# First output projection begun in the last head-pair step, its row norm by halves, cross keys and values ahead of their norm, cross probabilities left unnormalised

## What was changed

TensorE's matmuls of the first output projection are put in another order (by head pair, then by tile; into banks 2 and 3) and begun between the last step's transposes. VectorE's norm is split into `norm_stats` and `norm_apply` per half, with the clips of the weight tiles between them; the scales of those tiles are worked out ahead of the last copy of the attention output. The context's split moves ahead of the rounding on ScalarE and ahead of the scaling on GpSimd. The gate's high and low weights lie side by side, so that one matmul multiplies by both. The cross keys and values are projected ahead of the third norm's transposes. The cross probabilities are turned as the exponential leaves them; the residual multiplies by the reciprocal sum times the gate, and the bias is added to x by GpSimd.

```diff
 # GpSimd
+            pool.wait_ge(s["ctx_hi"], 1)
+            nc.gpsimd.tensor_tensor(cl[:], cT[:], ch[:].bitcast(F32), ALU.subtract).then_inc(s["ctx_lo"], 1)
+            rstd(1, halves=(0,))
             for g in range(8, 20):
                 dequant(st, qs, g, (s["q_clip"], g + 1), s["q_deq"])
-            rstd(1)
-            pool.wait_ge(s["ctx_hi"], 1)
-            nc.gpsimd.tensor_tensor(cl[:], cT[:], ch[:].bitcast(F32), ALU.subtract).then_inc(s["ctx_lo"], 1)
+            rstd(1, halves=(1,))
             pool.wait_ge(s["w_act"], 2)
+            pool.wait_ge(s["xl_ready"], 4)
...
+            nc.gpsimd.tensor_scalar(x_bias[:], biases[:, 1, :], tg[:, 1:2], None, ALU.mult).then_inc(s["x_bias"], 1)
             rstd(2)
-            for c in range(2):
-                normalise(2 * HP0, c, 4, P)
+            pool.wait_ge(s["nrm_ready"], 6)
+            pool.wait_ge(s["x_bias"], 1)
+            nc.gpsimd.tensor_tensor(x_tok[:], x_tok[:], x_bias[:].unsqueeze(1).to_broadcast([P, NT, D]),
+                                    ALU.add).then_inc(s["x_biased"], 1)
 # ScalarE
             attT_copies(HP0 - 1)
+            nc.scalar.activation(ch[:], cT[:], ACT.Copy).then_inc(s["ctx_hi"], 1)
...
-            rounds(st, qs, 0, 20, s["q_round"])
-            nc.scalar.activation(ch[:], cT[:], ACT.Copy).then_inc(s["ctx_hi"], 1)
+            rounds(st, qs, 0, 16, s["q_round"])
+            turn_hi(1, halves=(0,))
+            rounds(st, qs, 16, 20, s["q_round"])
...
-            turn_hi(1)
+            turn_hi(1, halves=(1,))
 # TensorE, first stretch
+            def output_steps(c, a, b):
+                for n in range(a, b):
+                    j, t = n // 4 - 1, n % 4
+                    out = ps[:, 2 + c, P * t:P * t + P]
+                    if j < 0:
+                        ins = T.matmul(out, ident, y_bias[:], start=(t == 0), stop=False, skip_group_check=True)
+                    else:
+                        o = 512 * c + P * t
+                        ins = T.matmul(out, big[:, j, o:o + P], wo0[:, j, :], start=False, stop=(j == 7),
+                                       skip_group_check=True)
+                if b == 36:
+                    ins.then_inc(s["y_ready"], 1)
             pair_step(HP0 - 1, LAST)
-            turn_probs(HP0 - 1)
+            output_steps(0, 0, 16)
+            turn_probs(HP0 - 1, (0,))
+            output_steps(0, 16, 18)
+            turn_probs(HP0 - 1, (1,))
+            output_steps(0, 18, 21)
             values0(HP0 - 1, 1)
-            for c in range(2):
-                output_projection(wo0, c, y_bias[:])
+            output_steps(0, 21, 32)
+            output_steps(0, 32, 36)
+            output_steps(1, 0, 24)
+            turn_norm(1, (0,))
+            output_steps(1, 24, 36)
...
-            turn_norm(1)
+            gate_logits(0, 0)
+            turn_norm(1, (1,))
-            gate_logits(0)
             gate_up(0, 0, 0, True)
+            gate_logits(0, 1)
             gate_up(0, 0, 1, True)
 # gate_logits(k, c), per tile t: two matmuls in place of mm3
+                    T.matmul(ps[:, LOGITS_BANK[k], o:o + 2 * E], xh[:, P * t:P * t + P], wg[:, w:w + 2 * E],
+                             start=True, stop=False, skip_group_check=True)
+                    ins = T.matmul(ps[:, LOGITS_BANK[k], o:o + E], xl[:, P * t:P * t + P], wg[:, w:w + E],
+                                   start=False, stop=True, skip_group_check=True)
 # VectorE, first stretch
+            quant_scales(qs, 0, 20, s["q_stats"], 8, lambda: V.tensor_copy(wsc[:], qs["scale"][:, 0:8]))
             (copy of the last attention output)
-            quant_scales(qs, 0, 20, s["q_stats"], 8, lambda: V.tensor_copy(wsc[:], qs["scale"][:, 0:8]))
-            for g in range(20):
-                dve.wait_ge(s["q_round"], g + 1)
-                clip(g, s["q_clip"])
-            norm(1, x_tok, nrm, False, residual("y_ready", 1, 0, 0))
+            clips(0, 6)
+            own = residual("y_ready", 1, 2, 0)
+            norm_stats(0, x_tok, False, own)
+            clips(6, 11)
+            norm_apply(1, 0, x_tok, nrm, False)
+            clips(11, 16)
+            turn_lo(1, halves=(0,))
+            clips(16, 20)
+            norm_stats(1, x_tok, False, own)
             V.tensor_tensor(wkv_l[:], bank(0), wkv_h[:].bitcast(F32), ALU.subtract).then_inc(s["w_dve"], 1)
+            norm_apply(1, 1, x_tok, nrm, False)
 # TensorE, second stretch
-            turn_norm(2)
-            (queries, then keys, by mm3; then values)
+            (keys by mm3, then values)
+            turn_norm(2)
+            for c in range(2):
+                pe.wait_ge(s["xl_ready"], 4 + c + 1)
+                mm3(bank(6 + c), wx_h[:, 0:P], wx_l[:, 0:P], xh[:, 512 * c:512 * c + 512],
+                    xl[:, 512 * c:512 * c + 512]).then_inc(s["x_proj"], 1)
...
-            turn_probs(HP0)
+            for c in range(2):
+                pe.wait_ge(s["a_exp"], 2 * HP0 + c + 1)
+                for t in range(4):
+                    ins = T.transpose(ps[:, 4 + c, P * t:P * t + P], prob[:, c, P * t:P * t + P], ident)
...
-                    ins = T.matmul(ps[:, 6 + c, P * t:P * t + P], ident, biases[:, 1, :], start=False, stop=True,
-                                   skip_group_check=True)
 # VectorE, second stretch
+            step(V.tensor_scalar(gm[:], rden[:, 0:NT], tg[:, 1:2], None, ALU.mult))
             attT_copy(HP0)
-            pre = residual("a_out", 2 * HP0 + 1, 6, 1)
+            def pre(c):
+                for t in range(4 * c, 4 * c + 4):
+                    o = P * (t - 4 * c)
+                    ins = V.scalar_tensor_tensor(x_tok[:, t, :], ps[:, 6 + c, o:o + P], gm[:, t:t + 1], x_tok[:, t, :],
+                                                 ALU.mult, ALU.add)
+                return ins
```

More of the change, by code:

```diff
@@ L67, in build @@
         tg = sb("tg", [P, 4])
-        wg_h = sb("wg_h", [P, 2 * E], F32R)
-        wg_l = sb("wg_l", [P, 2 * E], F32R)
+        wg = sb("wg", [P, 4 * E], F32R)
         half = sb("half", [P, NT])
@@ L103, in build @@
         y_bias = sb("y_bias", [P, D])
+        x_bias = y_bias
         lg = sb("lg", [P, NT, E])
@@ L168, in build @@
             "a_norm", "a_attT", "a_attT_act", "a_attT_dve", "a_out", "a_out_act", "a_out_dve",
-            "y_ready", "y_bias_ps", "y_bias_ready", "biases_in",
+            "y_ready", "x_bias", "x_biased", "y_bias_ps", "y_bias_ready", "biases_in",
             "logits", "g_sub", "g_exp", "gates", "gT", "gT_copied", "row0_ps", "row0", "gates_out", "rows_in0", "rows_in1", "rows_in2", "rows_in3",
@@ L192, in per_group, with gate_part @@
             return t.unsqueeze(2).to_broadcast([P, n, w])
+        gate_w = vec[:, V_WG0:V_WG0 + 2 * E].rearrange("p (k e) -> p k e", e=E)
+        def gate_part(t, part):
+            return t.rearrange("p (k a e) -> p k a e", a=2, e=E)[:, :, part, :]
         def of_tiles(t, m):
@@ L297, in _, with rstd @@
             pool.wait_ge(s["pool_set"], 1)
-            def rstd(k, dst=rs):
-                for c in range(2):
+            def rstd(k, dst=rs, halves=(0, 1)):
+                for c in halves:
                     pool.wait_ge(s["ve_ready"], 2 * k + c + 1)
@@ L369, in _ @@
                 expert_step(m, m % 4, 16 * (m // 4 + (m % 4 > 0)), m == 0)
+            pool.wait_ge(s["tanh_done"], 1)
+            pool.wait_ge(s["biases_in"], 16)
+            nc.gpsimd.tensor_scalar(x_bias[:], biases[:, 1, :], tg[:, 1:2], None, ALU.mult).then_inc(s["x_bias"], 1)
             rstd(2)
-            for c in range(2):
-                normalise(2 * HP0, c, 4, P)
+            pool.wait_ge(s["nrm_ready"], 6)
+            pool.wait_ge(s["x_bias"], 1)
+            nc.gpsimd.tensor_tensor(x_tok[:], x_tok[:], x_bias[:].unsqueeze(1).to_broadcast([P, NT, D]),
+                                    ALU.add).then_inc(s["x_biased"], 1)
             def real_w2(p):
@@ L463, in _ @@
             sc.wait_ge(s["vec_in"], 16)
-            nc.scalar.activation(wg_h[:], vec[:, V_WG0:V_WG0 + 2 * E], ACT.Copy).then_inc(s["hi_set"], 1)
+            nc.scalar.activation(gate_part(wg[:], 0), gate_w, ACT.Copy).then_inc(s["hi_set"], 1)
             nc.scalar.activation(tg[:], vec[:, V_GX:V_GX + 4], ACT.Tanh).then_inc(s["tanh_done"], 1)
@@ L467, in _, with turn_hi @@
             nc.scalar.activation(w_h[:, 0:2 * P], wst[:, 0, 0:2 * P], ACT.Copy).then_inc(s["a_w_h"], 1)
-            def turn_hi(k, scale=1.0):
-                for c in range(2):
+            def turn_hi(k, scale=1.0, halves=(0, 1)):
+                for c in halves:
                     sc.wait_ge(s["turned"], 2 * k + c + 1)
@@ L568, in _ @@
             attT_copies(HP0 - 1)
+            sc.wait_ge(s["ctx_in"], 32)
+            sc.wait_ge(s["a_proj"], proj_base(HP0 - 1, True))
+            nc.scalar.activation(ch[:], cT[:], ACT.Copy).then_inc(s["ctx_hi"], 1)
             sc.wait_ge(s["a_out"], 2 * HP0 - 1)
@@ L632, in _ @@
```

(183 more changed lines are left out.)

2 lines of the change are left out of this document (removed).

## What the kernel has to compute

```python
x = x + tanh(g_xattn[0]) * L0_xattn(layernorm(x), ctx, ctx)       # 16 heads of 64, causal, output projection Wo, bo
x = x + tanh(g_ffn[0])   * L0_ffn(layernorm(x))                   # 8 experts of 176, the best 2 by logits x @ w_gate
x = x + tanh(g_xattn[1]) * L1_xattn(layernorm(x), ctx)            # 1 head of 128: softmax(q @ k.T) @ v, no projection
x = x + tanh(g_ffn[1])   * L1_ffn(layernorm(x))                   # attention and 8 experts of 448, quantised weights
```

## The kernel as it stood

| | before |
|---|---|
| median of 3 runs | 496.54 us (495.21 to 497.16) |
| profiled execution | 495.99 us |
| its span | 494.2 us |
| mean granted TensorE clock | 0.904 |
| TensorE busy | 400.7 us (81%) |
| VectorE busy | 334.9 us (68%) |
| ScalarE busy | 202.9 us (41%) |
| GpSimd busy | 187.1 us (38%) |

### Its profile

How to read it: one execution, slowest core, us unless ns; L and a number is a source line. 1 busy time by engine, 2 the same in 40 slices (tenths; PEclk the granted TensorE clock), 3 DMA queues, 4 the chain that set the end, 5 groups by cost and what they waited for, 6 DMA issues and landing times.

```text
span 494.2 us, 8700 instructions
## 1 busy us (share of the span) xinstructions
PE 400.7 (81%) x3426; PEld 335.9 (68%) x3426; DVE 334.9 (68%) x751; ACT 202.9 (41%) x362; POOL 187.1 (38%) x184
## 2 busy tenths in 40 slices
PE   1888887759699899686343979989899989999993
PEld 1667576649577777576231856679798878878983
DVE  6478899867645574545799697745557797845445
ACT  3346665456323433131117072342452655643431
POOL 1033414324304766501309445455403544650222
PEclk9998999959958999968675799999889999999997
DMA  8301011010405234000000000004000000000001
GB/s 327 146 23 60 24 60 30 33 38 1 175 1 179 96 130 100 0 1 0 1 0 1 0 1 0 2 1 150 0 2 2 1 1 0 1 1 2 0 1 43
DMA packets 6375, 20.23 MB, mean 41 GB/s; under 512 B 952, under 2 KB 1208, under 8 KB 6080
## 3 DMA queue, kind: packets, MB, share of 16 engines
q1 hardware_dynamic: 6336, 19.70, 11.7%
HBM read 19.13 MB, written 0.56 MB: 40 GB/s over the span
## 4 chain that ended last, share of the span: by engine, by line
PE 50%; DVE 29%; POOL 10%; issue 5%; ACT 4%; DMA 1%; DVEq 0%; POOLq 0%; ACTq 0%
PE ps L1190 9%; PE ps L913 6%; PE ps L187 6%; PE ps L188 5%; PE ps L181 5%; PE ps L182 4%; PE ps L183 4%; PE ps L802 3%; POOL stg L316 2%; DVE den L1307 2%; DVE mx L1299 2%; DVE prob L1301 2%; PE ps L975 2%; PE ps L828 2%; DVE q1s L1604 1%
## 5 line engine op out<-in xcount | busy, mean ns | idle before, releaser
L1190 PEld LDWEIGHTS ps<-q1s,hid 128*128 128x128 f32 (+1 forms) x512 | 64.7, 192 | 9.1 <-issue 4.5
L1190 PE MATMUL ps<-q1s,hid 128*128 128x128 f32 (+1 forms) x512 | 67.3, 279 | 1.3 <-DVE hid L1689 1.3
L1702 DVE SCALAR_TENSOR_TENSOR hid<-ps,msc,act 128x512 f32<-128x512 f32 x56 | 41.8, 748 | 32.4 <-PE ps L1190 31.6
L744 ACT ACTIVATE act<-ps,msc 128x512 f32<-128x512 f32 x56 | 38.3, 687 | 55.2 <-PE ps L188 54.5
L187 PE MATMUL ps<-xh,w13T 128*128 128x512 f32 x112 | 50.4, 450 | 2.1 <-DVE hid L1702 0.9
L310 POOL TENSOR_TENSOR prob<-prob,rden 128x512 f32<-128x512 f32 x26 | 26.7, 1045 | 60.0 <-DVE rden L1309 60.0
L432 POOL TENSOR_TENSOR room<-room,hid 128x512 f32<-128x512 f32 x16 | 20.8, 1302 | 69.7 <-DVE hid L1689 69.4
L188 PE MATMUL ps<-xl,w13T 128*128 128x512 f32 x112 | 45.2, 404 | 0.0
L363 POOL TENSOR_TENSOR hid<-hid,room 128x512 f32<-128x512 f32 x22 | 29.1, 1326 | 32.8 <-ACT room L632 16.6
L913 PE MATMUL ps<-wo,room 128*128 128x128 f32 x256 | 32.3, 287 | 0.9 <-DVE room L1437 0.9
L913 PEld LDWEIGHTS ps<-wo,room 128*128 128x128 f32 x256 | 31.3, 203 | 1.2 <-ACT room L570 1.1
(11 more groups left out here) (251 smaller groups left out, 1039.7 us busy)
## 6 DMA issues: line engine op xcount, KB each, us to landing
room<-gates_dram SPq DMA_DIRECT2D x10, 512.0 KB, 5.1
stg<-wm_dram SPq DMA_DIRECT2D x8, 448.0 KB, 4.7
wst<-w_dram SPq DMA_DIRECT2D x8, 257.0 KB, 4.1
st<-wm_dram SPq DMA_DIRECT2D x4, 448.0 KB, 4.8
st<-wl_dram SPq DMA_DIRECT2D x1, 1280.0 KB, 9.4
room<-gu_dram SPq DMA_DIRECT2D x1, 1152.0 KB, 5.4
cT<-ctx_dram SPq DMA_DIRECT2D x2, 512.0 KB, 6.5
room<-d_dram SPq DMA_DIRECT2D x1, 704.0 KB, 6.6
```

The lines of the kernel that those rows point to most:

```text
L744: nc.scalar.activation(act[:, c, :], bank(c), ACT.Silu, scale=msc[:, g:g + 1]).then_inc(s["m_act"], 1)
L1190: ins = T.matmul(ps[:, 6 + c, P * t:P * t + P], hid[r, c, P * t:P * t + P], w2T[r, m, :], start=(m == lo and t == 0), stop=(m == hi), skip ...
L1702: V.scalar_tensor_tensor(hid[:, c, :], bank(2 + c), msc[:, g:g + 1], act[:, c, :], ALU.mult, ALU.mult).then_inc(s["m_up"], 1)
```

## On the chip

Change in run time: -4.5%.

| | before | after |
|---|---|---|
| median of four runs | 495.93 us | 474.22 us (472.23 to 474.69) |
| ratio, 95% interval | | 0.9553 (0.9528 to 0.9578) |
| profiled execution, its span | 495.99, 494.2 us | 474.69, 472.9 us |
| mean granted TensorE clock | 0.904 | 0.931 |
| TensorE busy | 400.7 us | 388.4 us (82%) |

The account below looks back on a forecast made before the run. In two stretches the chain of waits was taken to go through one engine at a time, so time removed should reach the end: 496.5 - 12 (first stretch) - 9.5 (cross-attention) = 475 us, range 469 to 483.

Parts of the forecast that it names:

- The projection's early start: First stretch: about 21 of 72 projection matmuls go into TensorE's waits (some 4.9 us); projection's end 7.5 us earlier, near 119.5.
- From the projection to the gating: First stretch, projection's end to gating: 10.6 us in place of 15.1, 4.5 less, by shorter normalisations and fewer logit matmuls.
- The last four normalisations: First stretch's norm: 3.74 us beside GpSimd's context subtraction should become about 1.1, as that subtraction runs earlier.
- one expert's half: First stretch, ahead of the other logits: one expert's half now comes first and gives 2.6 us back.
- The cross-attention: Second stretch: keys, values, normalisation, sum and bias matmuls leave the path; about 9.5 us less in all.
- To the first maximum: Cross-attention's start: keys and values leave the path behind the norm, 5.2 us, plus about 1 from TensorE's held clock.
- from there to the residual: Cross-attention's later part: GpSimd's normalisation (2.05 us), the sum ahead of it and bias matmuls leave the path, about 4.3.
- the four-part residual: Cross-attention's end: the residual in four operations a half, not one, costs about 1 us back.
- the way to 500 us: Strongest counter-case: norm waits and TensorE's clock drops through gating and experts, eating both gains; near 500 us; slower 0.03.
- the second half's norm made to wait: First stretch, part of the counter-case near 500 us: VectorE's interleaved clips, statistics and copies delay the second half's norm.

## Afterwards

### Why the prediction was right in its sum and off in its parts

The forecast was 475 us and the kernel takes 474.22. The main cause of the 21.7 us is that work came out of two chains in which one engine at a time was busy: the first half of the change alone (projection, norm and logits) took 481.38 us and the cross-attention's half alone 488.62, against 495.9 before. The order gives most of it. With the old order, and TensorE only kept busy so that its clock stayed up, the kernel took 488.70: a third of the gain could be had by the clock alone. At the same mean granted clock, 0.931, a profiled execution in the old order took 487.95 us and one in the new order 474.69. That the sum came within 1 us of the measured time is luck: errors in its parts, told below, cancelled.

- **The projection's early start.** The forecast put its end at 7.5 us earlier. From the last probabilities to the second half's residual it is 25.35 us before and 18.10 after, 7.25 less. Put back behind the values, the 21 early steps cost 5.6 us. The forecast priced them at 4.9 us, from a row in which 16 take 3.75 us at the low clock. That was a misreading: the row has 16 records, and each of these float32 matmuls is two (the 72 of the projection show as 144), so at the low clock 21 steps are worth twice the 4.9 us. That price came near what was measured by luck: the steps now run mostly at the high clock, at 0.22 us each, so that an error of two in the count and one of two in the clock cancelled. The rest of the 7.5 us had no price of its own in the forecast; with the 21 steps put back, the way from the last probabilities to the second half's residual is still 1.6 us shorter than before (23.77 against 25.35).
- **From the projection to the gating.** The forecast was 10.6 us in place of 15.1; it is 7.74. This is the term that was most mis-sized. The last four normalisations came down from 3.74 us to 1.12, as forecast. But the step by which one expert's half, put ahead of the other logits, would cost 2.6 us failed: its six matmuls run from 126.01, while ScalarE and VectorE split the normalised rows for the logits, which they need until 127.60 in any case; the logits start at 127.66, behind VectorE's `xl`, as the timeline of the changed kernel shows. Without that term the forecast of 10.6 would have been 8.0.

```profile
126.01 0.47 PE L181 MATMUL ps<-xh,gu_h 128*128 128x512 f32 x1
...
126.91 0.69 DVE L1323 SCALAR_TENSOR_TENSOR xl<-ps,xh 128x512 fp32r<-128x512 f32 x1 [1.04 <-ACT xh L485]
...
127.66 0.19 PEld L983 LDWEIGHTS ps<-wg,xh 128*128 128x128 f32 x1 [0.44 <-DVE xl L1323]
```

  And the logits behind it take 1.1 us in place of 5.3: 8 matmuls instead of 24, and 0.11 us each instead of 0.21, since the clock in this stretch is 1.00 where it was 0.72. The first and the last of the 24 in the chain of waits before:

```profile
136.81 0.34 PE ps L181
...
141.85 0.21 PE ps L183
```

- **The cross-attention.** The forecast was 9.5 us less; it is 11.2. To the first maximum it is 7.3 less (forecast 6.2), from there to the residual 4.6 less (forecast 4.3), and the four-part residual gives 0.75 back (forecast 1). In the old order with TensorE kept busy, the way to the first maximum took 15.71 us where it was 18.39, so 2.7 of the 7.3 us can be the clock. No run takes this half of the change apart further.
- **What was not foreseen in the sum.** The expert stage grew by 4.4 us; the forecast named lost clock there only as the way to 500 us. (The other part of that way, the second half's norm made to wait by VectorE's interleaved order, did not come: VectorE waited 0.17 us for TensorE ahead of the second half's residual at 121.01.) Before, half-speed matmuls of the first expert lasted through the whole gating (TensorE busy 8.01 of 8.29 us). Now they are done early, TensorE idles 3.73 us, and the clock falls: 0.52 from 134.65 to 140.00. With 28 transposes of the identity in that wait the stage is 3.0 us shorter, and the kernel takes 469.06 us. Most of the remaining 1.4 us can be an operation that the change also moved: VectorE's subtraction for the low part of the cross weights, which stood behind the third norm and now stands in the fourth expert step. TensorE waited up to 2.5 us for the next gate weights behind it, 0.9 before; moving it to the ninth step shortened the steps by 1.5 us, though no difference of the whole time was measured. The price depends on the rest, though: with the cross-attention's half alone, TensorE waited the same 2.5 us, and the expert stage took 62.69 us against 62.49 before, at a granted clock of 0.96 against 0.93. So that part of the 4.4 us stays open.

So two gains that came out larger than forecast (2.6 and 1.7 us) paid, by chance, for a loss of 4.4 us that the forecast left out.

The stretches of the changed kernel and of the one with the filled wait, behind the gating, show that loss (length, then busy us of PE, PEld, DVE, ACT, POOL; granted clock; DMA share; GB/s). The changed kernel:

```profile
134.65:140.00 5.35, 5.13 (x10) 2.07 (x9) 0.76 (x2) 2.56 (x6) 1.51 (x2) 0.52 0.27 68
140.00:146.00 6.00, 6.00 (x24) 5.14 (x23) 2.77 (x3) 1.21 (x4) 2.32 (x2) 0.58 0.79 294
```

With the wait filled, from the logits to the first gated product and on to the residual:

```profile
126.36:134.73 8.37, 7.45 (x46) 5.24 (x45) 5.76 (x22) 4.59 (x8) 0.16 (x1) 1.00 0.03 5
134.73:190.24 55.51, 50.12 (x289) 42.97 (x288) 29.93 (x54) 19.02 (x35) 34.86 (x26) 0.97 0.35 112
```

The normalisations' 3.74 us before were one operation of 2.36 us among others of 0.34; it began while GpSimd's subtraction ran, 130.35 to 132.69. The Trainium skill, SBUF — State Buffer, section Who interferes with whom, has the two engines share a port pair under an exclusive lock. The trace agrees: with the subtraction moved to 108.44 no normalisation of this second half stalls; no run moves the subtraction alone.

### What to carry to other kernels

In a chain that passes from engine to engine, look first for work whose inputs are ready earlier and put it into TensorE's waits: here 21 early matmul steps were worth 5.6 us, and by the traces keys and values ahead of the norm took about 5 us of matmuls off the path. Then ask what the shortened stretch does to the wait behind it, because an engine that finishes early idles: here TensorE idled 3.73 us and came back at half speed, and transposes of the identity in the wait took 3.0 us off the expert stage. Before a price is taken from a row, count whether a record is a whole matmul.

### What the runs showed of the hardware

The same kernel differs from run to run: the first half of the change alone took 477.23 to 483.98 us at mean clocks of 0.941 to 0.925, the changed kernel 472.23 to 474.69, the kernel with the filled wait 469.02 to 471.30. The idle wait ahead of the gating does not explain that by itself, as the first two both have it. After 3.73 idle us ahead of the gates' transposes, the gate matmuls of the second expert step started 0.23 us apart (the high level) in the trace of the first-half kernel, and the first three of them still 0.43 us apart (the low level) in that of the changed one. The Trainium skill, TensorE: Matmul & The Clock Gate, section Part 1: The HAM clock gate, calls the number of slow matmuls variable from run to run of one kernel. These two traces, of two kernels with the same order there, fit that, but no two traces of one kernel here show it.

VectorE's subtraction of 128 by 256 took 0.41 us where it began before GpSimd's product of 128 by 512, and 1.48 us when that product had begun first (157.70 and 158.01 in the changed kernel):

```profile
157.54 0.55 DVE L1596 TENSOR_TENSOR w_l<-wx_st,w_h 128x384 fp32r<-128x384 f32 x1
157.70 1.52 POOL L371 TENSOR_TENSOR hid<-hid,room 128x512 f32<-128x512 f32 x1 [1.63 <-DVE hid L1591]
158.01 1.48 DVE L1585 TENSOR_TENSOR gu_l<-room,gu_h 128x256 fp32r<-128x256 f32 x1
```

With the operation at 157.54 moved to a later step, the same subtraction began first, as GpSimd's product started at 152.34:

```profile
152.19 0.41 DVE L1591 TENSOR_TENSOR gu_l<-room,gu_h 128x256 fp32r<-128x256 f32 x1
```

One more operation ahead of it on VectorE, 0.55 us long, was enough here to push it behind the start of GpSimd's, and so cost more than its own length. The stall is not new with the change: in the kernel before, three of these subtractions in other steps took 1.46 to 1.54 us.
